# First cross-attention of a two-layer perceiver: the context norm's scale and shift move into the key weights and the rotated keys

## The edit

The turned rounds are no longer scaled and shifted. ScalarE rounds them straight from PSUM into `hiT`, VectorE subtracts straight from PSUM into `loT`. The scale goes into the key weights, while they are split (first half on ScalarE and VectorE) or in place ahead of the split (the rest). The shift becomes one number per key channel, Wk times the shift: sixteen one-column products in full precision on TensorE, in two groups of eight (`shifts`), copied by ScalarE (`keys_shift`) and added as the first operation of the sine and cosine multiplies. The load of x is issued behind the first half of the key weights, VectorE's order around the x statistics moves by one round, and two runs of `keep_clock` (6 and 3) are gone.

```diff
--- before.py
+++ after.py
@@ -377,10 +377,11 @@
         tiles = slice(part * 2, part * 2 + 2)
         sp.dma_start(k.raw[:, tiles, :], i.ctx.rearrange("(p k) d -> p k d", k=KT)[:, tiles, :]).then_inc(c.landed[part], 16)
     sp.dma_start(k.tables[:, :], i.tables).then_inc(k.tables_loaded, 16)
-    sp.dma_start(k.x[:, :], i.x).then_inc(k.x_loaded, 16)
     for part, done in enumerate((c.early_loaded, k.stream.loaded["a"])):
         cols = slice(part * HALF, part * HALF + HALF)
         sp.dma_start(k.stream.at("wk0", KD)[:, :, cols], i.wk0.rearrange("p (k n) -> p k n", k=KD)[:, :, cols]).then_inc(done, 16)
+        if part == 0:
+            sp.dma_start(k.x[:, :], i.x).then_inc(k.x_loaded, 16)
     k.stream.next += 1
     sp.dma_start(k.rows0[:, :, :], i.rows0).then_inc(k.rows0_loaded, 16)
     sp.dma_start(c.cos, i.cos).then_inc(c.angles_loaded, 16)
@@ -405,11 +406,24 @@
     k.stream.load(sp, len(k.stream.order))
 
 
+def keys0_shift(k, part):
+    return (k.psE, k.psB)[part][:, 0:PAIRS // 2]
+
+
 def cross0_weights_lo(engine, k, u):
 
     c, cols = k.c0, slice(2 * u * P, 2 * (u + 1) * P)
-    engine.tensor_tensor(c.wkl[:, :, cols], k.stream.at("wk0", KD)[:, :, cols], c.wkh[:, :, cols].bitcast(F32),
-                         ALU.subtract).then_inc(c.wk_lo, 1)
+    for d in range(KD):
+        last = engine.scalar_tensor_tensor(out=c.wkl[:, d, cols], in0=k.stream.at("wk0", KD)[:, d, cols],
+                                           scalar=k.table("g0")[:, d:d + 1], in1=c.wkh[:, d, cols].bitcast(F32), op0=ALU.mult,
+                                           op1=ALU.subtract)
+    last.then_inc(c.wk_lo, 1)
+
+
+def cross0_scaled_weights_lo(pool, k, u):
+    c, cols = k.c0, slice(2 * u * P, 2 * (u + 1) * P)
+    pool.tensor_tensor(c.wkl[:, :, cols], k.stream.at("wk0", KD)[:, :, cols], c.wkh[:, :, cols].bitcast(F32),
+                       ALU.subtract).then_inc(c.wk_lo, 1)
 
 
 def cross0_pool(pool, k):
@@ -420,8 +434,8 @@
                        channel_multiplier=1).then_inc(k.constants, 1)
     pool.wait_ge(c.turned_lo, CTX0_ROUNDS)
     for u in range(1, PAIRS // 2):
-        pool.wait_ge(c.wk_hi, 1 + u // 2)
-        cross0_weights_lo(pool, k, u)
+        pool.wait_ge(c.wk_hi, 2 + 2 * (u // 2))
+        cross0_scaled_weights_lo(pool, k, u)
     for u in range(KT):
         pool.wait_ge(c.rows_hi, u // 4 + 1)
         pool.tensor_tensor(k.lo[:, 1 + u, 0:D], k.raw[:, u, :], k.hi[:, 1 + u, 0:D].bitcast(F32), ALU.subtract).then_inc(c.rows_lo, 1)
@@ -465,8 +479,7 @@
     def parts_of_round(r):
 
         v.wait_ge(c.gained, r + 1)
-        chain(v.tensor_copy(k.hiT[:, :, round_cols(r)], k.gainedT[r % 2]))
-        v.tensor_tensor(k.loT[:, :, round_cols(r)], k.gainedT[r % 2], k.hiT[:, :, round_cols(r)].bitcast(F32),
+        v.tensor_tensor(k.loT[:, :, round_cols(r)], round_bank(k, r), k.hiT[:, :, round_cols(r)].bitcast(F32),
                         ALU.subtract).then_inc(c.turned_lo, 1)
 
     statistics(0)
@@ -474,18 +487,25 @@
     statistics(1)
     parts_of_round(0)
     normed_rows(1)
+    parts_of_round(1)
     v.wait_ge(k.x_loaded, 16)
     norm_stats(v, chain, q.n, k.x[:, :])
-    parts_of_round(1)
     v.wait_ge(c.wk_hi, 1)
     cross0_weights_lo(v, k, 0)
+    parts_of_round(2)
     v.wait_ge(k.rows0_loaded, 16)
     norm_gained(v, chain, q.n, k.x[:, :], k.y[:, :], k.rows0[:, 0, :], k.rows0[:, 1, :])
-    parts_of_round(2)
     parts_of_round(3)
     norm_copy(v, q.n, k.psD, k.yT[:, :, :])
 
+    def shifted(j, to, of, by):
+        return v.scalar_tensor_tensor(out=to, in0=of, scalar=k.keys_shift[:, j:j + 1], in1=by, op0=ALU.add, op1=ALU.mult)
+
     def multiply(j):
+        if j == 0:
+            v.wait_ge(c.gained, CTX0_ROUNDS + 1)
+        if j == PAIRS // 2:
+            v.wait_ge(c.gained, CTX0_ROUNDS + 2)
         v.wait_ge(c.keys, j + 1)
         need(v, c.scored, j - AHEAD0 + 1)
         if j == 0:
@@ -495,9 +515,9 @@
             if j in (1, 3):
                 for half in range(2):
                     part = slice(half * HALF, half * HALF + HALF)
-                    last = v.tensor_tensor(to[:, part], keys0_half(k, j, half), by[:, part], ALU.mult)
+                    last = shifted(j, to[:, part], keys0_half(k, j, half), by[:, part])
             else:
-                last = v.tensor_tensor(to, k.psA[:, :], by, ALU.mult)
+                last = shifted(j, to, k.psA[:, :], by)
             last.then_inc(done, 1)
 
     def rope(j):
@@ -546,32 +566,48 @@
             a.wait_ge(c.early_loaded, 16)
         else:
             k.stream.wait(a, "wk0")
-        a.activation(c.wkh[:, :, cols], k.stream.at("wk0", KD)[:, :, cols], ACT.Copy).then_inc(c.wk_hi, 1)
+        for d in range(KD) if part == 0 else ():
+            last = a.activation(c.wkh[:, d, cols], k.stream.at("wk0", KD)[:, d, cols], ACT.Copy, scale=k.table("g0")[:, d:d + 1])
+        if part == 1:
+            a.wait_ge(c.wk_hi, 3)
+            last = a.activation(c.wkh[:, :, cols], k.stream.at("wk0", KD)[:, :, cols], ACT.Copy)
+        last.then_inc(c.wk_hi, 1)
+
+    def weights_in_place(done, cols):
+        a.wait_ge(c.wk_hi, done)
+        for d in range(KD):
+            w = k.stream.at("wk0", KD)[:, d, cols]
+            last = a.activation(w, w, ACT.Copy, scale=k.table("g0")[:, d:d + 1])
+        last.then_inc(c.wk_hi, 1)
 
     def gain(r):
         a.wait_ge(c.turned, r + 1)
-        need(a, c.turned_lo, r - 1)
-        for d in range(KD):
-            last = a.activation(k.gainedT[r % 2][:, d, :], round_bank(k, r)[:, d, :], ACT.Identity, scale=k.table("g0")[:, d:d + 1],
-                                bias=k.table("b0")[:, d:d + 1])
-        last.then_inc(c.gained, 1)
+        a.activation(k.hiT[:, :, round_cols(r)], round_bank(k, r), ACT.Copy).then_inc(c.gained, 1)
+
+    def shift_copy(part):
+        a.wait_ge(c.turned, CTX0_ROUNDS + 1 + part)
+        pairs = slice(part * PAIRS // 2, (part + 1) * PAIRS // 2)
+        a.activation(k.keys_shift[:, pairs], keys0_shift(k, part), ACT.Copy).then_inc(c.gained, 1)
 
     deviations(0)
-    a.wait_ge(k.tables_loaded, 16)
     gain(0)
     deviations(1)
     gain(1)
+    a.wait_ge(k.tables_loaded, 16)
+    weights_hi(0)
     norm_root(a, q.n, 1.0 + EPS, EPS * EPS)
-    weights_hi(0)
     gain(2)
     gain(3)
-    weights_hi(1)
-
+    shift_copy(0)
+    weights_in_place(1, slice(HALF // 2, HALF))
     a.wait_ge(c.angles_loaded, 32)
     for quad in (1, 3):
         rows = slice(32 * quad, 32 * quad + 32)
         last = a.activation(c.sin[rows, :], c.sin[rows, :], ACT.Copy, scale=-1.0)
     last.then_inc(c.signed, 1)
+    shift_copy(1)
+    weights_in_place(2, slice(HALF, 2 * HALF))
+    weights_hi(1)
     query_scale(a, k, q)
     for part in range(2):
         tiles = slice(part * KT // 2, (part + 1) * KT // 2)
@@ -626,13 +662,23 @@
         last.then_inc(c.turned, 1)
         if r == 1:
             keep_clock(pe, k, k.psE, 10)
-        if r == CTX0_ROUNDS - 1:
-            keep_clock(pe, k, k.psE, 6)
+
+    def shifts(part):
+        k.stream.wait(pe, "wk0") if part else pe.wait_ge(c.early_loaded, 16)
+        for j in range(PAIRS // 2):
+            at = (part * PAIRS // 2 + j) * P
+            for d in range(KD):
+                last = pe.matmul(keys0_shift(k, part)[:, j:j + 1], k.stream.at("wk0", KD)[:, d, at:at + P],
+                                 k.table("b0")[:, d:d + 1], start=(d == 0), stop=(d == KD - 1))
+        last.then_inc(c.turned, 1)
+
+    pe.wait_ge(k.tables_loaded, 16)
+    shifts(0)
 
     def keys(j, halves=range(2)):
         need(pe, c.multiplied, max(0, j - 1) if j <= AHEAD0 + 1 else j)
         if j == 1:
-            pe.wait_ge(c.gained, 3 + halves.start)
+            pe.wait_ge(c.turned_lo, 3 + halves.start)
         if j % 2 == 0:
             pe.wait_ge(c.wk_lo, j // 2 + 1)
         cols = slice(j * P, (j + 1) * P)
@@ -656,13 +702,15 @@
     keys(0, range(0, 1))
     keys(1, range(0, 1))
     norm_turn(pe, k, q.n, k.y, k.psD)
+    shifts(1)
     keys(0, range(1, 2))
     keys(1, range(1, 2))
+    pe.wait_ge(c.gained, CTX0_ROUNDS + 1)
     query_project_tensor(pe, k, q, "wq0")
-    keep_clock(pe, k, k.psB, 3)
     query_turn_tensor(pe, k, q)
     keys(2)
     pe.wait_ge(q.blocks, q.nth)
+    pe.wait_ge(c.gained, CTX0_ROUNDS + 2)
     wv = k.stream.at("wv0", KD)
     for j in range(PAIRS):
         scores(j)
@@ -1736,6 +1784,7 @@
     folding = lambda nth: Names(nth=nth, **folds)
 
     k.x, k.y, k.yT, k.upper = sb("x", [N, D]), sb("y", [N, D]), sb("yT", [P, KD, N]), sb("upper", [N, D])
+    k.keys_shift = sb("keys_shift", [P, PAIRS])
     k.ident, k.rows0 = sb("ident", [P, P]), sb("rows0", [N, 3, D])
     k.tables, k.mask8 = sb("tables", [P, sum(w for _, w in TABLES)]), sb("mask8", [P, KT], U8)
     starts = dict(zip([n for n, _ in TABLES], np.cumsum([0] + [w for _, w in TABLES]).tolist()))
```

## The program it belongs to

```python
def layer_norm(x, g, b):
    mu = jnp.mean(x, axis=-1, keepdims=True)
    var = jnp.mean(jnp.square(x - mu), axis=-1, keepdims=True)
    return (x - mu) * jax.lax.rsqrt(var + EPS) * g + b

def apply_rope(x, cos, sin):
    d2 = x.shape[-1] // 2
    x1, x2 = (x[..., :d2], x[..., d2:])
    return jnp.concatenate([x1 * cos - x2 * sin, x2 * cos + x1 * sin], axis=-1)

# L0 cross-attention, keys alone:
#   keys = layer_norm(context, ln_ctx_g, ln_ctx_b) @ Wk     (1024x256 @ 256x1024)
#   keys = apply_rope(keys per head, cos, sin)
#   scores = queries @ keys.T, softmax, @ values, @ Wo + bo
# then self-attention, feed-forward, a second cross-attention, self-attention
# and a mixture of experts
```

## Baseline

| | us |
|---|---|
| median of 3 runs | 264.86 (264.74 to 265.01) |
| profiled execution, own time | 263.9 |
| its span, slowest core (all cores 259.1 to 262.1) | 262.1 |

### One profiled run, no edit

How to read it: one execution, slowest core, us unless ns; L and a number is a source line. 1 busy time by engine, 2 the same in 40 slices (tenths; PEclk the granted TensorE clock), 3 DMA queues, 4 the chain that set the end, 5 groups by cost and what they waited for, 6 DMA issues and landing times.

```text
span 262.1 us, 6317 instructions; the slowest of 8 cores (259.1 to 262.1 us)
## 1 busy us (share of the span) xinstructions
PE 238.9 (91%) x2671; PEld 182.0 (69%) x2671; DVE 159.3 (61%) x314; ACT 123.1 (47%) x205; POOL 67.2 (26%) x56
## 2 busy tenths in 40 slices
PE   0499989999998999899999998979989999999994
PEld 0495868988997654565664686969779877765552
DVE  0897899978772139775113568888886045364232
ACT  1163533546696578546141425644747342472210
POOL 1005727758433210000085000708270000000000
PEclk9999999999999999999999999999999999999999
DMA  5994789996606499422808940000089999970000
GB/s 78 320 327 159 178 238 273 266 258 216 203 3 220 168 274 348 174 54 110 316 6 244 315 198 3 3 3 3 1 250 307 322 361 328 350 295 0 3 0 10
DMA packets 9772, 47.05 MB, mean 180 GB/s; under 512 B 1552, under 2 KB 1936, under 8 KB 6800
## 3 DMA queue, kind: packets, MB, share of 16 engines
q1 hardware_dynamic: 9744, 46.65, 56.6%
HBM read 42.39 MB, written 0.07 MB: 162 GB/s over the span
## 4 chain that ended last, share of the span: by engine, by line
PE 64%; DVE 19%; ACT 7%; issue 6%; DMA 2%; DVEq 0%; ACTq 0%
PE psA L1107 5%; PE psE L92 3%; PE psE L1678 3%; PE psF L74 3%; ACT workspace L260 3%; DVE workspace L1215 3%; PE psF L75 2%; PE psF L76 2%; DMA raw<-in_ctx 2%; PE psE L83 2%; PE psB L74 2%; PE psA L74 2%; PE psB L107 2%; PE psE L114 2%; PE psA L75 2%
## 5 line engine op out<-in xcount | busy, mean ns | idle before, releaser
L273 POOL TENSOR_TENSOR pl<-workspace,ph 128x1152 fp32r<-128x1152 f32 x6 | 16.0, 2680 | 37.0 <-ACT ph L267 37.0
L74 PE MATMUL psF<-ctx_hi,ph 128*128 128x258 f32 x68 | 20.5, 301 | 0.9 <-DVE pl L273 0.9
L75 PE MATMUL psF<-ctx_lo,ph 128*128 128x258 f32 x68 | 19.2, 283 | 0.0
L76 PE MATMUL psF<-ctx_hi,pl 128*128 128x258 f32 x68 | 19.2, 283 | 0.0
L260 ACT ACTIVATE turned<-turned 128x1024 f32<-128x1024 f32 x8 | 8.5, 1061 | 13.4 <-DVE turned L511 13.4
L1215 DVE TENSOR_REDUCE workspace<-workspace 128x128 f32<-128x1152 f32 x6 | 13.3, 2229 | 1.7 <-ACT workspace L1276 1.3
L74 PEld LDWEIGHTS psF<-ctx_hi,ph 128*128 128x128 f32 x68 | 12.8, 189 | 1.5 <-DVE pl L273 1.1
L1039 POOL TENSOR_TENSOR slot_b<-slot_b,workspace 128x2048 f32<-128x2048 f32 x1 | 4.6, 4561 | 36.0 <-DMA slot_b<-in_f_w 36.0
L500 DVE TENSOR_TENSOR workspace<-psA,workspace 128x1024 f32<-128x1024 f32 x10 | 11.9, 1219 | 3.0 <-PE psA L76 3.0
L75 PEld LDWEIGHTS psF<-ctx_lo,ph 128*128 128x128 f32 x68 | 12.9, 190 | 0.0
L76 PEld LDWEIGHTS psF<-ctx_hi,pl 128*128 128x128 f32 x68 | 12.9, 189 | 0.0
(11 more groups left out here) (464 smaller groups left out, 676.9 us busy)
## 6 DMA issues: line engine op xcount, KB each, us to landing
workspace<-workspace SPq DMA_DIRECT2D x32, 128.0 KB, 2.9
turned_e<-in_e SPq DMA_DIRECT2D x3, 768.0 KB, 9.0
probs_e<-in_e SPq DMA_DIRECT2D x3, 768.0 KB, 16.3
rows_e<-in_e SPq DMA_DIRECT2D x3, 768.0 KB, 21.6
slot_b<-in_f_w SPq DMA_DIRECT2D x2, 1024.0 KB, 7.5
probs_h<-in_f_h SPq DMA_DIRECT2D x2, 1024.0 KB, 8.6
rows_h<-in_f_h SPq DMA_DIRECT2D x2, 1024.0 KB, 14.6
weights_e<-in_e SPq DMA_DIRECT2D x2, 768.0 KB, 13.0
```

The costliest lines, as they stand in the source:

```text
L74: pe.matmul(out, lh, rh, start=start, stop=False)
L75: pe.matmul(out, lh, rl, start=False, stop=False)
L76: return pe.matmul(out, ll, rh, start=False, stop=stop)
L273: engine.tensor_tensor(w.pl[e % 2][:, 0:w.tiles, :], pr, w.ph[e % 2][:, 0:w.tiles, :].bitcast(F32), ALU.subtract).then_inc(w.rested, 1)
```

## Expected

TensorE was taken to bound the first stage to the end of the third key pair, then VectorE; -0.2 + 1.1 + 0.1 = +1.0 us gave 265.8 us, range 264.2 to 267.2, slower 0.63.

## Measured

New time over old: 1.0098, so slower.

The changed kernel is slower: 267.5 us (267.52 and 267.55) against 264.8 us (264.73 to 265.01, 4 runs). Two further executions took 284.5 and 284.9 us, with mean granted clocks down to 0.87 and 0.85 on cores of one die; such slow ones also occur with the kernel before and are left out of every comparison here. The ratio is 1.0098, with a 95% interval of 1.0056 to 1.0140. The forecast was 265.8 us in a range of 264.2 to 267.2; the time lies above it.

The account below looks back on a forecast made before the run.

Parts of the forecast that it names:

- With one column each I estimate 0.07 us apiece, 1.1 us a group: One-column shift products on TensorE: sixteen records a group at 0.07 us, 1.1 us, at most 1.8 us; between key halves +1.1 us.
- The first group: Eight shift multiplies on TensorE ahead of the keys: 1.1 us in place of 1.34 us of clock-keeping, -0.2 us.
- VectorE and ScalarE would have the weight remainder ready sooner: Ahead of the keys: about 1.7 us of casts and detour leave the chain; remainder ready near 17.6 instead of 18.08 us.
- A rival on the slow side: Thin multiplies on TensorE let the clock drop, 0.21 instead of 0.11 us a record: 267.5 us; no chance of its own given.
- The 0.86 us of clock-keeping: On TensorE between the key halves: it only filled the wait for ScalarE's query scaling, so removing it gives nothing back.
- The three-operand multiplies: Sine and cosine multiplies: +0.06 us each, about eight on VectorE's stretch of the path, +0.4 us, perhaps 0.1 us showing.
- The sum: Whole kernel: -0.2 + 1.1 + 0.1 = +1.0 us, giving 265.8 us.
- handed on undiminished: After the first stretch: the added +1.0 us reaches the end in full, as the chain stays on TensorE and VectorE.

## Review

### Why the prediction was wrong in size

The main cause: the change puts eight full-precision products of one column each between the two halves of the first keys, on TensorE's part of the path. They cost 1.8 us on every core as sixteen records (the profile shows two for each such product), each with a load of 128x128 weights, and 1.3 to 1.6 us more on the cores whose clock falls behind them. Without this group the changed kernel took 264.17 us, 0.9992 of the kernel before, where the whole change stands at 1.0100 (1.0077 to 1.0124) in its second measurement and 1.0098 in its first. Added alone to the kernel before it gave 1.0109.

- The step that failed: *"With one column each I estimate 0.07 us apiece, 1.1 us a group"*. This term of the sum was mis-sized, and the 0.07 us stood in no row. Sixteen one-column records took 1.88 us, 0.117 us each, and 1.98 us with 128 columns in each instead of one. What repeats in both is a load of a 128x128 weight tile in each record, and these loads follow one another through the whole group; with weight tiles of 64 columns, full-precision records took 0.048 us each. That the load sets the pace is read from these rows; no run took the loads away and kept the products. The forecast knew 0.11 us a record at 128 columns and took it for an upper bound that one column would undercut; it was the price. From the chain before, sixteen records at 0.11 us would have given 1.8 us. The Trainium skill, page "TensorE: Matmul & The Clock Gate", section "LDWEIGHTS (loading the stationary operand)", gives a load's time as its columns divided by 1.2, in ns, which is 107 ns for 128 columns. The trace agrees in the pace, 105 to 117 ns from one record to the next, while a single load record lasts up to 192 ns and overlaps its neighbours.

- The first group was forecast to replace 1.34 us of clock-keeping and so to gain 0.2 us. It took 1.68 us of the chain, so at that place TensorE gained nothing: the same price, mis-sized again. The keys started 8.5 us after the first normalised row (8.9 us when the kernel was profiled again), against 8.6 us before. Without either group they started at 7.7 us and the time was 0.9974 of the kernel before: the gain that the change makes by splitting straight from PSUM is 0.9 us in the median, and the first group takes 0.8 us of it back. That VectorE and ScalarE would have the weight remainder ready sooner was right (7.8 us after the first normalised row instead of 8.5 us). The forecast also read one core, whose TensorE was busy right up to the keys; before the change TensorE waited 0.45 to 0.67 us for that remainder on five of the other seven.

- A rival on the slow side was named, that thin multiplies let the clock drop and 267.5 us comes out, and it was left outside the range. That its number is the measured one is luck: it came from records at 0.21 us instead of 0.11 us, and the thin records took 0.117 us, at a granted clock of 1.00. (In the rows that it took for a low clock, 12.05 to 16.13 us of the kernel before, the granted clock reads 1.00 too.) What happens is a fall behind the thin products, on some cores in each execution: 16 of 32 mean clocks were at 0.995 or less in the changed kernel and 14 of 32 with the second group alone, where wide products of the same number had 1 of 80 and 0 of 32. The granted clock stands at 0.50 for over 3 us behind the group, a 512-column key multiply there takes 0.43 us instead of 0.23 us, and first key product to first scores took 15.5 us instead of 14.1 us. The slowest of eight cores sets the time, and each of ten executions with the thin group had at least two cores with a low clock; in six the slowest core was one of them, in two it tied with a core at full clock, and in two it was at full clock. Wide in place of thin products gave 1.0053 (1.0026 to 1.0080) instead of 1.0100 (1.0077 to 1.0124) in the changed kernel, on different chips, each against the kernel before, and 1.0069 instead of 1.0109 in the kernel before, with intervals that overlap: about 1 us. The same page of the Trainium skill, section "Part 1: The HAM clock gate", describes a clock gate with a half-rate state of 1.2 GHz and a full-rate state of 2.4 GHz; the trace agrees, with 0.50 and 1.00 as the two levels of this fall and 0.80 only where a stretch holds both.

- The 0.86 us of clock-keeping between projection and query turn were forecast only to fill a wait, so that their removal gives nothing. Right: from the end of the projection to the third key pair core 0 took 1.36 us before and 1.33 us after, now as 0.61 us of ScalarE and 0.66 us of turning.

- The three-operand multiplies were forecast to add 0.06 us each, of which perhaps 0.1 us shows. The price was right, 1281 ns against 1219 ns at 1024 columns. Nothing of it shows: from first scores to the end cores took 231.8 us before and, where no pause fell in it, 231.8 us after.

- The sum was therefore +1.0 us where +2.5 to +2.7 us was measured: 1.8 us for the second group instead of 1.1 us, about 1 us of clock on the slowest core that the sum had at nothing, and 0.2 us or so that stays between first key product and first scores even without the second group (12.3 against 12.1 us), less what an earlier start gives on some cores. The step that time added here is handed on undiminished was right: the wide second group alone lengthened it by 1.8 us and the time by 1.8 us. The direction was right.

What stays open: why the first group, as thin, is not followed by a fall (without the second group 1 of 80 clocks was low). Open too is a pause of TensorE behind or inside the third pair's scores, which waits for nothing that the profile shows: 0.7 to 1.8 us long on four cores after, 0.5 us on one before. The first profiled execution's slowest core had the longest, with a second fall of the clock behind it. In the first 60 us such pauses of 0.7 to 1.8 us stood on 15 of the 40 cores profiled with a second group, thin or wide, and on none of the 24 without one, which had two of 0.4 and 0.5 us. So they may be a part of the loss on single cores. As they came with wide products too, where the time rose by no more than the 1.8 us of the stretch, they are not the main cause. They were not isolated.

### What to carry to other kernels

Here a matrix product with one moving column took as long as one with 128. Before moving a bias or a shift onto TensorE, count its 128x128 weight tiles times the records that each makes, at the pace that wide multiplies of the same precision show in the trace. Keep such products out of the critical part of TensorE's order. And where all of several cores must finish, a clock loss on a third to a half of them touches every execution, as it did in all ten here, so a rival of that kind belongs inside the range.

### What the runs showed of the hardware

TensorE's records showed it busy without a gap from the thin products to the end of the fall, and the granted clock still went to half. Eight full-precision multiplies of 128x128 weights made sixteen records in 1.7 to 2.0 us whether they moved 1 or 128 columns. With 1 column in the second group 35 of 80 core readings had a mean clock of 0.995 or less, with 128 columns 1 of 112, in the kernel before 1 of 248.
